# Three reorderings in a software-pipelined attention step: a remainder ahead of a rotation sum, token copies ahead of a swap, a gate product behind a projection

### What does this kernel compute?

```python
h = tok_ref(x, ...)                       # [8, 256, 512]
h = h + attn_ref(layernorm(h), w_q, w_k, w_v, w_o)
h = h + ffn_ref(layernorm(h), ...)
# attn: 16 query heads, 4 key/value heads of 128; RoPE; causal; softmax
q = q * cos + rotate_half(q) * sin;  k = k * cos + rotate_half(k) * sin
probs = softmax(q @ k.T / sqrt(128) + causal_bias);  out = (probs @ v) @ w_o
# ffn: 8 gates a token
score = (einsum(select_weight, x_diff / |x_diff|) ** 2).sum(-1)
gate = sigmoid(slope * (score - center));  best = gate.max();  n = gate.argmax()
y = (1 - best) * x + best * (bias[n] + degen[n] @ (update[n] @ (x - debias[n])))
```

### What was edited?

Three pairs of calls trade places, and no arithmetic changes. On VectorE the keys' `rope_add` goes behind `finish` (group 3, b = 3 to 6) and behind `xt_rest` (group 0, b = 1 to 5). On ScalarE `xt2` goes ahead of the swap of the first pair of query heads (group 3, b = 2 to 6). On TensorE the gate's product of the step b = 2 of group 3 goes from between the two query projections to behind both; at the other steps it stays.

```diff
@@ ScalarE, step
                 swap(i + 1, (0,), key_bank(*after))
+                if needs_ffn(g, at):
+                    xt2(b - 2, 3)
                 swap(i + 1, (1,))
                 if needs_xt(g, at):
                     xt1(b + 2)
-                if needs_ffn(g, at):
-                    xt2(b - 2, 3)
                 swap(i + 1, (2,))
@@ VectorE, step
                 rope(i + 1, 1)
-                rope_add(i + 1, 0)
                 if needs_finish(g, at):
                     finish(b - 3)
                 if needs_xt(g, at):
                     xt_rest(b + 2)
+                rope_add(i + 1, 0)
                 if needs_ffn(g, at):
                     gate_read(b - 2)
@@ TensorE, step
                         update_product(b - 3)
-                    if needs_ffn(g, at):
-                        if at == 2:
-                            pe.wait_ge(ffn_in, 32)
-                        pe.wait_ge(xt_hi, b * 2 + (2 * NB - 2))
-                        pe.wait_ge(swapped, i * 3 + 4)
-                        pe.wait_ge(kq_cos, i * 3 + 4)
-                        gate_product(b - 2)
+                    if needs_ffn(g, at) and at > 2:
+                        gate_part()
+
+                def gate_part():
+                    if at == 2:
+                        pe.wait_ge(ffn_in, 32)
+                    pe.wait_ge(xt_hi, b * 2 + (2 * NB - 2))
+                    pe.wait_ge(swapped, i * 3 + 4)
+                    pe.wait_ge(kq_cos, i * 3 + 4)
+                    gate_product(b - 2)
...
                 project(i + 1, *step_after(g, b, at), between)
+                if needs_ffn(g, at) and at == 2:
+                    gate_part()
```

### What did one profiled run look like?

One profiled execution on the slowest core, in us unless ns is written; L12 is line 12 of the kernel. 1 busy time (PEld: TensorE's weight loads), 2 busy tenths in 40 slices (PEclk: granted clock), 3 DMA queues, 4 the chain that ended last, 5 costly groups with the idle time before them and its releaser, 6 DMA issues.

```text
span 826.1 us, 19513 instructions
## 1 busy us (share of the span) xinstructions
PE 742.3 (90%) x6904; PEld 673.2 (81%) x6904; DVE 584.1 (71%) x1603; ACT 444.9 (54%) x1236; POOL 438.9 (53%) x663
## 2 busy tenths in 40 slices
PE   0376798889889999999999999999999999999996
PEld 0166677789879999999998999999999988888873
DVE  7999867766765676676665565555566778888876
ACT  6634446545435667656575565555566655545432
POOL 1497846533334647655556464444474756565532
PEclk9999999899999999999999999999999999999999
DMA  9034641100001010300001020000020000000304
GB/s 215 1 65 94 154 128 36 45 1 7 8 6 46 16 50 8 102 6 6 6 8 58 1 90 8 7 7 6 3 66 7 28 8 8 7 6 20 89 6 96
DMA packets 38127, 31.59 MB, mean 38 GB/s; under 512 B 23790, under 2 KB 29294, under 8 KB 38070
## 3 DMA queue, kind: packets, MB, share of 16 engines
q1 hardware_dynamic: 37926, 30.77, 14.4%
q10 hardware_dynamic: 144, 0.07, 0.0%
HBM read 20.34 MB, written 10.49 MB: 37 GB/s over the span
## 4 chain that ended last, share of the span: by engine, by line
PE 61%; DVE 12%; POOL 12%; issue 9%; ACT 3%; DVEq 0%; DMA 0%; POOLq 0%; ACTq 0%
PE bank_quad L1509 13%; PE bank_quad L1510 13%; PE bank_quad L1511 13%; PE bank_pair L1509 3%; PE bank_pair L1510 3%; PE bank_pair L1511 3%; POOL sm L684 3%; POOL w_lo L559 2%; PE bank_pair L1705 1%; PE bank L1705 1%; PE bank L1709 1%; POOL kq_lo L651 1%; DVE bank_pair L1137 1%; PE bank L1509 1%; PE bank_pair L1695 1%
## 5 line engine op out<-in xcount | busy, mean ns | idle before, releaser
L1509 PE MATMUL bank_quad<-xt_hi,w_hi 128*128 128x256 f32 (+1 forms) x568 | 159.6, 281 | 0.0
L1510 PE MATMUL bank_quad<-xt_hi,w_lo 128*128 128x256 f32 (+1 forms) x568 | 158.9, 280 | 0.0
L1511 PE MATMUL bank_quad<-xt_lo,w_hi 128*128 128x256 f32 (+1 forms) x568 | 158.6, 279 | 0.0
L413 POOL TENSOR_TENSOR spare<-cst 1x1 f32<-1x1 f32 x86 | 17.2, 200 | 216.9 <-DVE rinv L1390 150.8
L646 POOL TENSOR_TENSOR swap<-swap,cst 128x512 f32<-128x512 f32 (+1 forms) x96 | 105.1, 1106 | 43.3 <-ACT swap L871 43.2
L1230 DVE TENSOR_TENSOR kq<-kq,swap 128x512 f32<-128x512 f32 (+1 forms) x96 | 99.2, 1050 | 39.5 <-POOL swap L646 38.1
L928 ACT ACTIVATE sm<-sm,mx 128x128 f32<-128x128 f32 (+1 forms) x256 | 113.6, 445 | 23.3 <-DVE mx L1378 23.2
L1509 PEld LDWEIGHTS bank_quad<-xt_hi,w_hi 128*128 128x128 f32 x568 | 106.8, 188 | 0.0
L1510 PEld LDWEIGHTS bank_quad<-xt_hi,w_lo 128*128 128x128 f32 x568 | 106.6, 188 | 0.0
L1511 PEld LDWEIGHTS bank_quad<-xt_lo,w_hi 128*128 128x128 f32 x568 | 106.3, 187 | 0.0
L684 POOL TENSOR_SCALAR sm<-sm,rinv 128x128 f32<-128x128 f32 (+1 forms) x256 | 104.1, 419 | 0.9
(11 more groups left out here) (343 smaller groups left out, 2135.8 us busy)
## 6 DMA issues: line engine op xcount, KB each, us to landing
mixed<-st SPq DMA_DIRECT2D x32, 128.0 KB, 2.0
x<-mixed SPq DMA_DIRECT2D x32, 128.0 KB, 3.0
out<-x SPq DMA_DIRECT2D x32, 128.0 KB, 2.3
raw<-in_w_qkv SPq DMA_DIRECT2D x8, 384.0 KB, 3.9
raw<-in_w_o SPq DMA_DIRECT2D x10, 256.0 KB, 2.8
norm_mem<-in_w_qkv SPq DMA_DIRECT2D x6, 384.0 KB, 4.2
later_v<-v_next SPq DMA_DIRECT2D x16, 128.0 KB, 1.7
v_next<-later_v SPq DMA_DIRECT2D x16, 128.0 KB, 2.0
```

What stands on the lines that cost most here:

```text
L1509: mmul(dst, lh, rh, start=start and k == 0, stop=False, skip_group_check=True)
L1510: mmul(dst, ll, rh, start=False, stop=False, skip_group_check=True)
L1511: last = mmul(dst, lh, rl, start=False, stop=stop and k == n - 1, skip_group_check=True)
```

### What were the times without the change?

| | |
|---|---|
| time, median of 3 | 826.97 us (826.48 to 827.36) |
| the profiled execution: time, span | 828.13 us, 826.1 us |
| TensorE (PE) busy | 742.3 us, 90% |
| VectorE (DVE) busy | 584.1 us, 71% |
| ScalarE (ACT) busy | 444.9 us, 54% |
| GpSimd (POOL) busy | 438.9 us, 53% |
| chain that ended last, by engine | PE 61%, DVE 12%, POOL 12%, issue 9%, ACT 3% |

### Did it help?

The edit saved 2.6% of the run time.

The changed kernel takes 805.76 us (805.05 to 806.10) against 827.05 us of the kernel before: 21.3 us less, ratio 0.9742 with a 95% interval of 0.9725 to 0.9759.

A forecast was written before the change was run, and what follows sets the result against it. The prediction took TensorE, 90% busy, to hold the steady steps, its idle time being what can be won: 11.2 + 1 + 2 = 14.2 us, hence 827.0 - 14.2 = 812.8 us, range 809.5 to 817.5.

The forecast's parts named there:

- 11.2 us of waits in group 0: Group 0: TensorE's transposes of the probabilities wait for `xt_lo` in four steps, longest 3.9 us; all 11.2 us taken as removed.
- 2 us in group 3: Group 3: the gate's product waits less for ScalarE's copy; up to 3.2 us, of which 2 counted.
- clock term: TensorE around its 3.9 us wait in group 0: granted clock 0.84; less idle time gives back about 1 us.
- the move of `finish` into an idle stretch: VectorE, group 3: `finish` also moves into an idle stretch; no size given.
- The moved gate product: Group 3, first gate step: product now behind the queries; its 1.6 us wait is within the up to 3.2 us.
- The rival, 839.5 us: Keys' sum and second swap late at next scores, 1.3 us in five group 0 steps, 1.2 in five group 3; chance 0.02.

### Why was the forecast right in direction and too small?

The forecast was a sum of three terms: 11.2 us of waits in group 0, 1 us of TensorE's clock, and 2 us in group 3, 14.2 us in all. The change won 21.3 us by the times, 22.7 us between the two traces. All three terms had the right sign; the second and third were too small.

**The main cause is the token remainders in group 0, and that step was right.** The forecast said that VectorE's remainders fit into its idle time ahead of the keys' rotation sum, and that TensorE's transposes then find them done. With this move alone the kernel took 812.76 us where the one before took 827.71, ratio 0.9832, 13.9 us less (11.4 to 16.4); by the traces, the first five steps of group 0 fell from 122.9 to 107.3 us. TensorE's waits on the remainders, 11.2 us in four steps, are gone.

**Why there was so long a wait: the sum ran against GpSimd.** The keys' sum took 2.72 us. With GpSimd's next products held back until it was done, and the old order otherwise kept, it took 0.43 us, and the kernel took 815.44 us where it took 827.71, ratio 0.9869. The sum was 2.3 us shorter and TensorE's wait 2.0 us shorter (0.44 us where it was 2.44); the order of the calls laid the overlap on the path. The forecast named the overlap and went by its measured length, which was enough for the sum. The Trainium skill, page "SBUF — State Buffer", section "SBUF: two separate sides", says that VectorE and GpSimd share one pair of ports as an exclusive lock, and that a VectorE instruction with two SBUF inputs needs it against a GpSimd instruction that reads SBUF. By that rule the sum, with two SBUF inputs, waits, and a remainder, with one of its inputs in PSUM, does not; the trace agrees: 0.43 against 2.72 us for the sum, 0.69 us for a remainder alongside GpSimd's work.

**The clock term was mis-sized: 1 us forecast, near 4 us measured.** It was taken from one row, the granted clock of 0.84 in the 22 us around the longest wait. That row allowed for up to 3.5 us (0.16 of 22 us), and the step b = 4, at 0.93, was not priced. Before, TensorE ran at half rate, the lower of its two levels, from about 157 to 164 us, which began inside the wait of 3.9 us, and for some 3 us from about 236 us, 1.2 us after a wait of 2.4 us had ended. Of the 15.7 us that the five steps lost, the earlier starts of the transposes make 11.8 us (4.0, 2.6, 2.6 and 2.6 us, counted from each step's scores). The other 3.9 us fell almost wholly in the two steps with half clock, 2.3 and 1.6 us; TensorE is busy for 4.9 us less in the five steps. With the waits kept but filled with dummy matmuls the kernel took 824.53 us against 827.71, ratio 0.9965, 2.9 us less. The same five steps took 118.9 us, against 122.0 to 123.0 in four traces with the waits unfilled. In the step b = 4 the filling alone took the half clock away and 1.6 us with it. For b = 1 the price is less clean, since that trace had another stretch at half clock just ahead of it.

**Group 3 was the largest miss: 2 us forecast, 7 us measured.** The forecast saw there only the gate product's wait for ScalarE's copies, 1.6 us in four steps and 1.6 us once. The four steps b = 3 to 6 also had a wait at their end: the next scores stood still for VectorE's residual sum, 2.3 us in all in the list of waits. At the end of b = 4, 0.93 us passed from the start of the last matmul to that of the scores, and 0.22 us after the change. VectorE, not ScalarE, ended the step. With only the copies moved ahead of the swap, the kernel took 827.33 us against 828.30, ratio 0.9997: the gate's wait went, and the wait at the scores grew from 2.3 to 3.3 us. With only `finish` moved ahead of the keys' sum it took 823.37 us against 828.30, ratio 0.9938, 5.1 us less: `finish` fills VectorE's idle time, and the first query pair's sum, now done ahead of a GpSimd product and not beside it, takes 0.69 us and not 1.71 (step b = 4). The keys' sum still takes 1.48 us there; in the changed kernel it takes 0.75 us. With both, 821.01 us against 827.71, ratio 0.9916, and the four steps b = 3 to 6 fell by 6.4 us, where the two moves alone gave 4.4 and 0.0. The copies were worth 2 us only once VectorE was early. The forecast mentioned the move of `finish` into an idle stretch and gave it no price. That is the step that failed: it put the win of VectorE's order in group 3 at nothing, where it made 4.4 us alone and opened the way for 2.0 us more, and with the clock term it left the sum 7.1 us short.

**The moved gate product won nothing.** In the first gate step (b = 2) the product had waited 1.6 us. The copies alone cut this to 0.8 us and the step from 23.01 to 22.24 us. Moving the product behind the queries took the other 0.8 us away, but the next scores then waited 0.6 us for VectorE's residual sum, and the step took 22.24 us; with the product in its old place and the copies and `finish` moved it took 22.23 us. The forecast allowed for this, as VectorE's gate work starts later, and did not price it by itself.

**The rival, 839.5 us,** held that the late keys' sum and the late second swap would hold up the next scores. Neither did: the step b = 2 of group 0 is 21.86 us long with TensorE busy for all of it, and so is the step b = 4 of group 3, at 22.95 us.

What stays open: why the half clock followed only one of the three waits of 2.44 us (b = 2 to 4). In the kernel before and in two experiments that left group 0 as it was, it was that of b = 4; in a third it was that of b = 3. A further stretch at half clock, between 136 and 146 us, stood in three of the experiments' traces, one of them with group 0 unchanged, and not in the traces before and after. Nothing run here explains either.

### What carries over to other kernels?

Where an engine runs a fixed order, put what is ready into the idle time ahead of an instruction that waits, above all if that instruction will then be slow beside another engine. Before pricing a removed wait, list every wait of the step and ask which engine ends it: a wait that is taken away early in the step comes back at its end, unless the engine that ends the step is freed too, and two moves can be worth more together than apart. Behind a TensorE wait look at the granted clock of the next few microseconds as well, in every step and not in one.

### What did the runs show of the hardware?

- A VectorE sum of two SBUF tensors (128x256) took 0.43 us alone and 2.72 us beside two GpSimd products of 1.2 us each. It started 0.06 us after the first of them and ended 0.28 us after the second, so it was held through both and not through one. A larger one (128x512) took 0.68 us alone and 1.75 us when GpSimd's products ran during its first 1.2 us. A VectorE subtraction with one input in PSUM took 0.68 us either way.
- The time lost in this way did not go by the size of the held instruction: one of 128x16 elements took 0.18 us alone and 1.10 us beside a GpSimd product. So moving a call can shift the loss onto another instruction without lowering it.
- Idle time of TensorE cost more than its length: transposes that started 11.8 us late in all brought 3.9 us of slower matmuls. Dummy matmuls in the wait gave 2.9 us of the run's time back with nothing else changed.
